# Attention block on one core: x's low parts after the addition at a batch's end, with GpSimd behind both

## The diff under test

In the last pair of a batch, the low parts of x for pieces 0 to 4 move from the start of slots 2 to 6 to behind the addition (and ahead of the maximum, in slot 2) of the same slots; the sixth stays at the start of slot 7. GpSimd's subtraction in slots 2 to 6 waits for that low part too. ScalarE centres pieces 3, 4 and 5 in slots 4, 5 and 6 and not 3, 4 and 5, each directly ahead of its high part.

```diff
@@ gpsimd
                 pool.wait_ge(p_sum, added(s))
                 if unit_of(s) is not None:
                     pool.wait_ge(w_lo_done, unit_of(s) + 1)
+                if b + 1 < B and pair == PAIRS - 1 and 2 <= g < 1 + CT:
+                    pool.wait_ge(x_lo, (b + 1) * CT + g - 1)
                 wait(pool, pv, s - 1)
                 nc.gpsimd.tensor_tensor(pl[:, s % 2, :], p_f[:, s % 2, :], ph[:, s % PH, :].bitcast(F32), ALU.subtract).then_inc(p_lo, 1)
@@ scalar
                 if s < TILES and b + 1 < B and pair == PAIRS - 1:
-                    if 1 <= g < 1 + CT:
+
+                    if 1 <= g <= 3:
                         normalise_hi(b + 1, g - 1)
-                    if g < CT:
-                        centre(b + 1, g)
+                    if g in (0, 1, 2, 4, 5, 6):
+                        j = g - (g > 3)
+                        centre(b + 1, j)
+                        if j > 2:
+                            normalise_hi(b + 1, j)
@@ vector
-                if last and 2 <= g < 2 + CT:
-                    normalise_lo(b + 1, g - 2)
+                if last and g == 1 + CT:
+                    normalise_lo(b + 1, CT - 1)
@@ vector, behind the addition
                 if s < TILES and unit_of(s) is not None:
                     split_low(unit_of(s))
+                if last and 2 <= g < 1 + CT:
+                    normalise_lo(b + 1, g - 2)
                 if t == 2:
                     for m in maxes:
                         maximum(hd + 1, m, ps_m)
```

## The program it belongs to

```python
def _ref(x, in_proj_w, in_proj_b, out_proj_w, out_proj_b):
    b, c, h, w = x.shape                                   # 8, 768, 32, 32
    s = h * w
    xs = x.reshape(b, c, s).transpose(0, 2, 1)
    qkv = xs @ in_proj_w.T + in_proj_b
    q, k, v = jnp.split(qkv, 3, axis=-1)
    ...                                                    # 12 heads of 64
    scores = jnp.einsum('bhqd,bhkd->bhqk', q, k) / jnp.sqrt(jnp.float32(64))
    attn = jax.nn.softmax(scores, axis=-1)
    out = jnp.einsum('bhqk,bhkd->bhqd', attn, v)
    out = out.transpose(0, 2, 1, 3).reshape(b, s, c)
    out = out @ out_proj_w.T + out_proj_b
    return out.transpose(0, 2, 1).reshape(b, c, h, w)

x = x + _ref(_gn(x), in_proj_w, in_proj_b, out_proj_w, out_proj_b)
```

## Baseline

| | |
|---|---|
| time, median of 3 | 3797.82 us (3794.8 to 3798.38) |
| the profiled execution | 3787.35 us, its span 3785.6 us |
| busy share of the span | TensorE 95%, VectorE 74%, GpSimd 65%, ScalarE 59% |
| chain that ended last | TensorE 75%, VectorE 10%, ScalarE 5%, GpSimd 3% |
| L555, GpSimd's pl | 768 of mean 2440 ns |
| L698, VectorE's xl from xs | 42, of 1267 to 2602 ns, median 1282 |
| TensorE's L885 waiting for xl | 7.3 us in all |

### Profiler output for the unedited kernel

How to read it: one execution, slowest core, us unless ns; L and a number is a source line. 1 busy time by engine, 2 the same in 40 slices (tenths; PEclk the granted TensorE clock), 3 DMA queues, 4 the chain that set the end, 5 groups by cost and what they waited for, 6 DMA issues and landing times.

```text
span 3785.6 us, 45148 instructions
## 1 busy us (share of the span) xinstructions
PE 3614.9 (95%) x15968; PEld 2871.5 (76%) x15968; DVE 2803.9 (74%) x2707; ACT 2236.9 (59%) x2422; POOL 2454.9 (65%) x1360
## 2 busy tenths in 40 slices
PE   7888889999999999999999999999999999999998
PEld 5666667777777777777787777877777777777876
DVE  6777777777777777777777777777777777777772
ACT  4655565656665666555656566656565656665652
POOL 2655666766676667666666676667666766676763
PEclk9999999999999999999999999999999999999998
DMA  3322233333332333333332433233333333322343
GB/s 101 96 78 88 84 109 112 108 132 111 118 106 101 129 122 120 103 118 106 121 119 94 140 108 129 98 102 136 113 118 104 106 132 105 126 95 84 120 150 125
DMA packets 184575, 423.25 MB, mean 112 GB/s; under 512 B 21920, under 2 KB 32800, under 8 KB 184352
## 3 DMA queue, kind: packets, MB, share of 16 engines
q1 hardware_dynamic: 184352, 420.37, 32.9%
HBM read 326.18 MB, written 93.72 MB: 111 GB/s over the span
## 4 chain that ended last, share of the span: by engine, by line
PE 75%; DVE 10%; ACT 5%; issue 4%; POOL 3%; DMA 2%; SPq 1%; POOLq 0%; DVEq 0%; ACTq 0%
PE ps_c L885 23%; PE ps_m L915 10%; PE ps_s L994 8%; PE ps_s L996 8%; PE ps_o L945 7%; PE ps_o L948 7%; PE ps_c L903 7%; DVE sums L812 4%; ACT work L650 2%; POOL pl L555 2%; PE ps_m L1025 2%; DVE nmx L736 2%; DMA qb<-max_row 1%; ACT work L661 1%; ACT ph L654 1%
## 5 line engine op out<-in xcount | busy, mean ns | idle before, releaser
L555 POOL TENSOR_TENSOR pl<-work,ph 128x1024 fp32r<-128x1024 f32 x768 | 1873.9, 2440 | 1184.6 <-DVE sums L812 844.2
L650 ACT ACTIVATE work<-ps_s 128x1024 f32<-128x1024 f32 x768 | 785.0, 1022 | 1081.3 <-PE ps_s L996 1077.9
L736 DVE TENSOR_REDUCE nmx<-ps_m 128x1 f32<-128x1024 f32 x764 | 932.4, 1220 | 361.9 <-PE ps_m L915 361.8
L812 DVE TENSOR_TENSOR sums<-sums,work 128x1024 f32<-128x1024 f32 x576 | 890.8, 1547 | 108.0 <-ACT work L650 104.9
L654 ACT ACTIVATE ph<-work 128x1024 fp32r<-128x1024 f32 x768 | 815.2, 1061 | 24.3
L915 PE MATMUL ps_m<-ka,qa 128*128 128x512 f32 x1528 | 504.5, 411 | 97.6 <-POOL qa L517 46.7
L994 PE MATMUL ps_s<-qa,ka 128*128 128x512 f32 x1536 | 515.5, 417 | 33.6 <-DMA qb<-max_row 32.3
L945 PE MATMUL ps_o<-ph,v 128*128 128x512 f32 x1536 | 488.2, 399 | 2.3 <-DVE work L825 2.3
L996 PE MATMUL ps_s<-qb,kb 65*128 65x512 f32 x1536 | 490.1, 401 | 0.0
L948 PE MATMUL ps_o<-pl,v 128*128 128x512 f32 x1536 | 484.9, 397 | 3.4 <-POOL pl L555 3.4
L885 PE MATMUL ps_c<-xh,wqk_h 128*128 128x512 f32 x1152 | 454.3, 394 | 8.8 <-DVE xl L698 7.3
(11 more groups left out here) (144 smaller groups left out, 4598.4 us busy)
## 6 DMA issues: line engine op xcount, KB each, us to landing
w_h<-wo_hi_scratch SPq DMA_DIRECT2D x86, 384.0 KB, 4.3
w_l<-wo_lo_scratch SPq DMA_DIRECT2D x86, 384.0 KB, 5.3
wqk_h<-w_hi_scratch SPq DMA_DIRECT2D x84, 384.0 KB, 4.2
wqk_l<-w_lo_scratch SPq DMA_DIRECT2D x84, 384.0 KB, 4.6
work<-inv_scratch SPq DMA_DIRECT2D x96, 256.0 KB, 3.6
o_scratch<-oh SPq DMA_DIRECT2D x94, 256.0 KB, 2.0
o_scratch<-ol SPq DMA_DIRECT2D x94, 256.0 KB, 2.3
work<-x_dram SPq DMA_DIRECT2D x90, 256.0 KB, 3.0
```

The costliest lines, as they stand in the source:

```text
L555: nc.gpsimd.tensor_tensor(pl[:, s % 2, :], p_f[:, s % 2, :], ph[:, s % PH, :].bitcast(F32), ALU.subtract).then_inc(p_lo, 1)
L650: nc.scalar.activation(p_f[:, s % 2, :], ps_s[:], ACT.Exp, scale=SCALE).then_inc(p_exp, 1)
L736: nc.vector.tensor_reduce(nmx[:, hd % 2, m:m + 1], bank[:], AX_X, ALU.max, negate=True).then_inc(max_done, 1)
L812: nc.vector.tensor_tensor(sums[:], p_f[:, (s - 1) % 2, :] if t == 1 else sums[:], p_f[:, s % 2, :], ALU.add).then_inc(p_sum, 1)
```

## Timing with the edit

About level: a run takes 0.39% more time than it did.

| | before | after |
|---|---|---|
| median | 3797.82 us (3794.1 to 3799.65) | 3811.46 us (3810.03 to 3816.41) |
| the profiled execution, its span | 3787.35, 3785.6 us | 3810.42, 3808.6 us |
| ratio to before | | 1.0039, interval 1.0029 to 1.0050 |

The change makes the kernel 13.6 us slower, 0.39%. The profiled execution of before lies 10 us under its own median, so a difference of the two traces (23.0 us of span) overstates the loss. Of these 23.0 us, 16.3 lie in the seven batch ends (439.5 us before, 455.8 us after) and 5.2 between them, where the change does nothing.

A forecast was written before the change was run, and what follows sets the result against it. TensorE was taken to wait for VectorE's row maxima in seven stretches of some 38 us; 0.7 us by seven is 5 us, plus 1 us for more contended ends, giving 3792 us, between 3784 and 3800.

The forecast's parts named there:

- the gain in slot 3: Slot 3: no low part ahead of the maximum, the contended 1.99 us gone; 0.3 us of this shows per batch end.
- one low part leaves the front of slot 6's maximum: Slot 6: one low part fewer ahead of the maximum, moved to slot 7; another 0.4 us at most per batch end.
- slot 7 free: Slot 7: has no maximum, so it was to take the low part leaving slot 6's front; no cost given.
- ends 0.4 us later, with more than a step to spare: GpSimd: starts 1.28 us later, takes about 2.44 us in place of 3.31, so ends 0.4 us later with over a step spare.

## Looking back

### Why the prediction was wrong

The prediction was 3792 us, 6 us faster; measured were 3811.46 us, 13.6 us slower. (A slot is one of the 16 steps of a pair of heads; a batch end is the last pair of a batch, of which there are seven with a next batch; a low part is the second piece of an x that was split in two, of which VectorE forms six in each batch end; pl is the low part of the probabilities, formed by GpSimd.)

**The main cause of the loss.** The order puts two low parts of x, not one, between the last maximum of slot 6 and the end of the chain that TensorE runs in slot 7, which reads both; and GpSimd's new wait in slot 6 hangs on the first of them. TensorE waits 1.33 + 0.43 us for low parts in slot 7, before 0.31 us, and GpSimd starts its work of slots 7 to 10 late. Cut by stage, the changed kernel's seven batch ends lose 0.6 us in slots 2 to 7, 8.6 us in slots 7 to 9 and 7.1 us in slots 9 to 14, in traces whose spans differ by more than the medians do. Of the last two together, 7.5 us are waits for GpSimd, 7.0 us are the same matmuls taking longer, and 1.0 us is what the waits for low parts (9.7 us more) cost beyond the shorter wait for the row of maxima behind them (8.8 us less).

Two shares of the loss were shown by runs. With only the fifth low part moved behind slot 6's addition and all else as before, the kernel was 5.1 us slower (ratio 1.0014, 1.0004 to 1.0024). With all of the change but GpSimd's waits, it was 9.4 us slower (1.0021, 1.0012 to 1.0030) and not 13.6 (1.0039, 1.0029 to 1.0050). With the wait gone from slot 6 alone it was 10.1 us slower, and slots 9 to 14 fell from 178.2 to 164.0 us while slots 7 to 9 rose from 89.6 to 100.0 us, for the subtraction then ran against the sixth low part.

**Right: the gain in slot 3.** The forecast was that the row maxima hold TensorE in slots 3 to 5, that the low parts between them keep their number, and that the freed and no longer contended low part of slot 3 gives 0.3 us. From the exponential of slot 3 to that of slot 4 it was 6.53 us before and is 6.11 us after: 0.42 us.

**The step that failed first: "one low part leaves the front of slot 6's maximum", for 0.4 us.** The one that leaves is the one that slot 3 was already credited with; directly ahead of slot 6's maximum one stands as before. It is the fourth, at the end of slot 5 (1.27 us, with 0.73 us of another read and then the maximum at 1.20 us, the same row as before). And the first low part, which had its place in slot 2 ahead of everything that waits, now stands in front of slot 2's maximum. From the exponential of slot 2 to the start of slot 6's maximum it is 24.32 us, before 24.36 us. The 0.42 us of slot 3 are lost again in slot 6, which takes 4.97 us and not 4.60: slot 5's addition takes 1.86 us and not 1.50, for more of it now falls into an operation of GpSimd's that has moved later (1.30 us from 961.83), and TensorE waits 0.32 us for the maximum. Slots 2 to 7 of the second batch end take 26.82 us, before 26.87 us. The count was made slot by slot (it also took slot 3's second maximum and its addition for slot 4's); written out as one sequence, the new order has its doubled place behind slot 6's addition.

**The term that was missing: the reader.** The prediction called slot 7 free because it has no maximum. It has TensorE's chain that reads the last three of the six pieces, and that chain runs as soon as TensorE gets there. The profile of before had the warning: of TensorE's wait for low parts, 7.3 us in all, 0.3 to 0.4 us lay in each end, which meant that the sixth low part was already just late. A stage with that little slack takes no further 2.31 us of VectorE.

**Also wrong: that GpSimd "ends 0.4 us later, with more than a step to spare".** In slots 3 and 4 the first half holds: pl takes 2.38 and 2.39 us in place of 3.31 and 3.32 us and ends 0.38 and 0.34 us later, counted from the next slot's exponential. In slot 2, where it took 2.39 us before already, it ends 1.2 us later. In slot 6 the wait is for the late low part: pl starts at 971.58 us, 2.46 us behind the end of the addition, and then needs 4.51 us because the next addition takes its turn too. Its subtractions of slots 6 and 7 and the copies of q and k follow one another without a gap, and the copies that slot 10's maximum needs come too late. In the third batch end TensorE waits for them 2.02 us, 1.77 us before; in the fourth and sixth it waits 1.75 and 2.04 us where it did not wait at all; over all seven it is 11.7 us, before 8.2 us. For pl itself TensorE waits 4.0 us in slots 7 to 9, where it did not wait before.

**And TensorE's clock, for which the prediction had no term.** The 101 matmuls of slots 9 to 14 are busy 24.7 us and not 23.2 in the third batch end, and 24.7 and not 22.9 us in the sixth, with a granted clock of 0.94 where it was 1.00. Over the seven ends the matmuls of slots 7 to 14 are busy 7.0 us longer in all, of which the clock is a part only: those of slots 7 to 9 of the third batch end are busy 9.8 us and not 9.2 with a clock of 1.00 in both kernels.

On the contention, the Trainium skill (SBUF — State Buffer, section "SBUF: two separate sides") states that VectorE's operations with two SBUF inputs and those of GpSimd's that read SBUF share a pair of ports as an exclusive lock, which whoever starts first holds for its whole instruction. The traces agree within 0.2 us: a subtraction that starts 0.21 us behind a low part of 1.28 us takes 3.31 us and not 2.39 (it would be 3.46 if it stood still until the low part's end), and the low part keeps its 1.28 us. Started the other way round, 1.25 us behind a subtraction of 3.34 us, the low part takes 3.18 us (by the same sum 3.37).

**What was tried against it.** The late copy of the turned maxima was ruled out: with the copy ahead of the fifth low part the kernel took 3812.88 us, as the changed one. The order within slot 6 was ruled out: with the fifth low part ahead of the addition it took 3812.88 us too. The waits in place in the kernel before, with one more in slot 1 and none in slot 6, took 3814.4 us; 18.3 us of the loss lay in slots 2 to 7, since the wait in slot 1 held up the copies of q and k, and 2.6 us in slots 7 to 14.

**Open.** How the remaining 4 us between "the fifth moved alone" (1.0014) and "all but the waits" (1.0021) part among the first four low parts, ScalarE's later centring and noise; the intervals overlap. The changed kernel with only the fifth low part put back to the start of slot 6 wasn't run, and it is the test that would size the main cause within the change. Why the clock fell in some batch ends and not in others is not shown either.

### What to carry to other kernels

Before moving work of an engine to a later place, write its old and new order as one sequence and find where two pieces now follow each other; the price is set there, by whoever reads the second one, and not where the pieces were taken from. A wait that shields two engines from each other buys busy time, and is worth having only where neither result is due soon: here it saved GpSimd 24 us in slots 2 to 7 that nobody needed and pushed it into a queue that others wait for. A small wait at a reader (0.3 us) in the profile of before says that the slack there is nil. How much a longer one costs is told by the next wait on the same engine: here 8.8 of 9.7 us were taken back by it.

### What the runs showed of the hardware

TensorE's clock can add to such a stall. In the second batch end the stretch from slot 7 to slot 9 ran at a granted clock of 0.86 before and 0.77 after, that is, partly on the lower of its two levels (1.2 of 2.4 GHz), with idle times of TensorE of 0.31 and 1.47 us before, and of 1.33, 0.43 and 0.85 us after:

```profile
965.39:977.95 12.56, 10.79 (x43) 8.23 (x42) 8.23 (x7) 6.17 (x7) 11.14 (x7) 0.86 0.22 84
```
```profile
968.50:983.30 14.80, 12.19 (x43) 8.90 (x42) 7.80 (x8) 6.16 (x7) 13.28 (x7) 0.77 0.23 88
```

The same 43 matmuls are busy 12.19 us in place of 10.79, so 1.4 of the 2.24 us that this stretch lost is slower work and not waiting. The first term of such a sum is the idle time; it should carry a second one for this. And it isn't steady: the third batch end ran this stretch at 1.00 in both kernels, with idle times of the same size (0.30 and 1.46 us before; 1.34, 0.43 and 0.71 us after). So the price of a stall can't be read from its length alone.
